# A factorised tower with gathered embeddings: clears between the gathers of GpSimd, and looser waits for them

## The chip, the cores and the metric

The kernel runs on one core of a Trainium2 chip. The metric is the device time of one execution in microseconds. Before the change it is 525.36 us, the median of three runs (524.34 to 526.45). The profile is of one further execution.

## The reference, cut to what matters

There are 32 embedding tables with rows of 64 float32, and 1024 samples. For each sample one row is looked up in every table. Then all 496 pairs of fields are combined by a matrix of their own, and a small network follows:

```
e  = stack([tbl_f[ids[:, f]] for f in range(32)], axis=1)          # 1024 x 32 x 64
z_p = sum((e[:, i] @ W[p]) * e[:, j], axis=-1)  for each pair p = (i, j), i < j     # 1024 x 496
h  = concatenate([z, dense_ctx], axis=1)                           # 1024 x 512
h  = relu(h @ W_top1 + b_top1)                                     # 512 to 512
h  = relu(h @ W_top2 + b_top2)                                     # 512 to 256
y  = h @ W_top3                                                    # 256 to 1
```

## The kernel before, in words

The samples are taken in four quarters of 256, two tiles of 128 each. Fields are taken in pairs: field pair m holds fields 2m and 2m + 1, and m runs from 15 down to 0. All 496 matrices are loaded once, by SP, and stay in SBUF.

**Gathers.** GpSimd (POOL) issues 256 indirect DMAs, numbered through the quarters: four for a field pair in a quarter (two tiles, two fields), 64 a quarter, 128 rows of 256 bytes each (L625). Four more, between gathers 63 and 64, fetch the rows of W_top1 (L614). The rows of a quarter go into one of two buffers, so the gathers of quarters 2 and 3 wait until all work of the quarter two before is multiplied. Each gather also waits until a number of pieces of work has been multiplied; `pieces_before` (L130) gives that number from AHEAD and APART (L113), and for the first field pairs a second limit applies, from the number of pieces that can be made of the fields which lie LAG pairs back:

```
n = int(max((g - AHEAD) * APART, (g - FIRST_AHEAD) * FIRST_APART if g < 4 * FP else 0))
if g // 4 - LAG <= FP:
    n = min(n, WITHIN[max(0, g // 4 - LAG)])
```

**Batches.** When the rows of one or two field pairs have landed, PE transposes them into the PSUM tensor `turned` (L805) and ScalarE (ACT) copies them into X (L720). `make_batches` says which pairs go together: in quarter 0 the list BATCHES, in the others two at a time. The row lists of X and of the gathered rows are both double-buffered by quarter.

**Pieces.** A quarter has 62 pieces of work, 248 in all. A column piece has PE multiply X by matrices, with samples along the free axis (L840, or L853 for the pairs inside a field pair, called own); VectorE (DVE) multiplies the result with X (L672 in two halves for an own piece, L680 where two field pairs share a piece, L684 else), and PE sums it over partitions with a window of ones (L866). A row piece has samples on the partitions (L845); DVE multiplies it with the gathered rows (L692), and the sum over 64 columns is made by ACT in 16 instructions with an accumulator (L737), by DVE (L701), or, after the last gather, by POOL in six additions that halve the width (L642). The result of a projection lies in a ring of three PSUM slots.

**Layers.** When a quarter's sums are complete, they are copied and transposed and the three layers run (L884, L906, L915), in quarters 0 to 2 in steps between the pieces, in the last quarter at the end, after the last sum.

**The order.** All of this is written out ahead by a planner in the program, `Order` (L181 on). It keeps a modelled time for each engine (constants WORK, GATHER, LANDING and others, L49 to L52), and takes the candidate that could begin first; ACT_SLACK, DVE_SLACK, MARGIN and NEAR shift its choices, and X_WAIT and MLP_WAIT say how many pieces at least lie between two batches or two steps of the layers when pieces are ready. The engines then run that order, each waiting on semaphores.

Of the kernel before, what the change touches and what calls it, by code (L numbers as in the profile page):

```python
# [12 lines left out]
P = 128  # L13
# [3 lines left out]
FP = F // 2  # L17
BANK = 512
QB = 256
QUARTERS = B // QB  # L20
# [14 lines left out]
LAG = 2  # L35
# [2 lines left out]
ROW_PRODS = 5  # L38

BATCHES = [2, 2, 2, 1, 1, 1, 1, 2, 2, 2]  # L40

MLP_STAGES = [("zT", 0), ("layer1", 0), ("layer1", 1), ("layer1", 2), ("layer1", 3), ("layer2", 0), ("layer2", 1), ("layer3", 0)]
MLP_APART = 4
X_WAIT, MLP_WAIT = 10, 16


WORK, OWN, SUM, SET, TRANSPOSE, LAYER, SWITCH, RELOAD = 0.85, 1.85, 0.215, 0.15, 0.12, 1.72, 0.1, 0.12
MULTIPLY, ROWSUM_DVE, ROWSUM_ACT, ROWSUM_POOL, COPY, RELU, SIGNAL = 1.23, 1.23, 3.9, 4.8, 0.6, 0.47, 0.12
GATHER_FIRST, GATHER, LANDING, W_FIRST, W_PAIR = 3.5, 1.25, 6.0, 6.0, 0.1  # L49
ACT_SLACK, DVE_SLACK, MARGIN, NEAR, LAST_LEAD, POOL_AFTER = 0.5, 0.6, 1.0, 0.3, 0.1, 4.0  # L50


def first_pair(i):
# [55 lines left out]


GATHERS = 4 * FP * QUARTERS
GROUP, AHEAD, APART, LAG = 1, 32, 0.95, 3
FIRST_AHEAD, FIRST_APART = 16, 0.5  # L113


def first_gather(q, m):
    return 4 * (FP * q + FP - 1 - m)
# [12 lines left out]
def pieces_before(g):  # L130

    if g % GROUP:
        return 0
# [3 lines that stand above are left out]
    return max(0, n)  # L137
# [31 lines left out]
def make_batches():  # L169

    batches = []
    for q in range(QUARTERS):
        m = FP
        for n in BATCHES if q == 0 else [2] * (FP // 2):
            batches.append((q, list(range(m - 1, m - 1 - n, -1))))
            m -= n
    return batches


class Order:  # L180
# [5 lines left out]
    def __init__(self):  # L186
        self.columns, self.rows = make_work()
        self.batches = make_batches()
        self.plan, self.work = [], []
        self.pe = self.dve = self.act = self.pool = self.bank = 0.0  # L190
        self.fill, self.held, self.x_work = None, False, 0
        self.end, self.gathered = [], []
        self.left = [0.0] * RING
        self.column_work, self.row_work, self.waiting = [], [], []
        self.row_end, self.sum_end, self.z_end = {}, {}, {}
        self.sums = self.batch = 0
        self.x_ready = {}
        self.mlp, self.stage, self.mlp_ready, self.mlp_work = 0, 0, 0.0, -99
        self.w_ready, t = {}, W_FIRST
        for m in range(FP - 1, -1, -1):  # L200
            t += (2 * (F - 1 - 2 * m) - 1) * W_PAIR
            self.w_ready[m] = t
# [4 lines left out]
    def landed(self, q, m):  # L207

        last = first_gather(q, m) + 3
        while len(self.gathered) <= last:  # L210
            g = len(self.gathered)
            begin = self.gathered[-1] if g else GATHER_FIRST
            if g == first_gather(1, FP - 1):
                begin += CHUNKS * GATHER
            if g in (first_gather(2, FP - 1), first_gather(3, FP - 1)):
                before = g // (4 * FP) - 2
                if not self.done(before):
                    return None
                begin = max(begin, max(e for e, x in zip(self.end, self.work) if x[1] == before) + SIGNAL)
            n = pieces_before(g)  # L220
            if n > len(self.end):
                return None
            if n:
                begin = max(begin, self.end[n - 1] + SIGNAL)
            self.gathered.append(begin + GATHER)
        return self.gathered[last] + LANDING

    def on_pe(self, what, begin, length):
# [158 lines left out]
    def next(self):  # L387
# [13 lines left out]
        if work and self.fill not in ("sum", "x"):  # L401

            if len(self.work) - self.x_work < X_WAIT and self.batch > len(BATCHES):
                found.pop("x", None)
# [36 lines left out]
def dlrm_tower(nc, dense_ctx, ids, tables, W, W1, b1, W2, b2, W3, w1_index, out):  # L441
    plan, work, batches = make_plan()
    ctx = ExitStack()
    with ctx:
        def sb(name, shape, dt=F32):
            return ctx.enter_context(nc.sbuf_tensor(name, shape, dt))

        def sem(name):
            return ctx.enter_context(nc.semaphore(name))
# [16 lines left out]
        h1 = sb("h1", [P, H1 // P, QB])  # L466
        h2 = sb("h2", [P, H2 // P, QB])
        y = sb("y", [1, QB])
        w1_sb = sb("w1_sb", [P, CHUNKS, H1])
        w2_sb = sb("w2_sb", [P, H1 // P, H2])  # L470
        w3_sb = sb("w3_sb", [P, H2 // P])
# [22 lines left out]
        act_summed = sem("act_summed")  # L494
        pool_summed = sem("pool_summed")
        halved = sem("halved")
        summed = sem("summed")
        z_copied = sem("z_copied")
        layer_summed = sem("layer_summed")
# [41 lines left out]
        for x in work:  # L541
            n = len(columns_before)
# [17 lines left out]
        def z_nat_free(eng, q):  # L560

            if q >= 2:
                eng.wait_ge(transposed, copies["zT", q - 2])
# [36 lines left out]
        @block.gpsimd  # L600
        def _(pool):
            nc.gpsimd.memset(ident[:, :], 0.0).then_inc(ident_zeroed, 1)
            pool.wait_ge(ident_zeroed, 1)
            nc.gpsimd.affine_select(out=ident[:, :], in_=ident[:, :], compare_op=ALU.not_equal, fill=1.0, base=0,
                                    pattern=[[-1, P]], channel_multiplier=1).then_inc(ident_ready, 1)
            pool.wait_ge(ids_loaded, 16)
            for q in range(QUARTERS):
                if q >= 2:

                    pool.wait_ge(multiplied, work_of_quarter[q - 2])  # L610
                if q == 1:
                    pool.wait_ge(index_loaded, 16)
                    for c in range(CHUNKS):
                        pool.indirect_dma_start(  # L614
                            out=w1_sb[:, c, :], out_offset=None, in_=W1,
                            in_offset=bass.IndirectOffsetOnAxis(ap=w1_index_sb[:, c:c + 1], axis=0),
                        ).then_inc(w1_loaded, 16)
                for m in range(FP - 1, -1, -1):
                    for n in range(4):
                        t, f = n // 2, 2 * m + n % 2  # L620
                        before = pieces_before(first_gather(q, m) + n)
                        if before:

                            pool.wait_ge(multiplied, before)
                        pool.indirect_dma_start(  # L625
                            out=rows[:, q % 2 * QT + t, f * D:(f + 1) * D], out_offset=None, in_=tables[f],
                            in_offset=bass.IndirectOffsetOnAxis(ap=ids_sb[:, QT * q + t, f:f + 1], axis=0),
                        ).then_inc(rows_gathered[q % 2][m], 16)

            halvings = 0  # L630
            for what, w in plan:
                if what == "poolsum":
                    x, n = work[w], rows_before[w]
                    pool.wait_ge(multiplied, w + 1)
                    z_nat_free(pool, x[1])
                    column = 16 * ROW_UNITS.index(x[3:5])
                    of = row_products[:, n % ROW_PRODS, :, :].rearrange("p o (j d) -> p (o j) d", d=D)

                    d = D // 2
                    while d:  # L640
                        to = of[:, :, 0:d] if d > 1 else z_nat[:, x[2] % (2 * QT), column:column + 16].unsqueeze(2)
                        ins = nc.gpsimd.tensor_tensor(to, of[:, :, 0:d], of[:, :, d:2 * d], ALU.add)  # L642
                        if d > 1:
                            halvings += 1
                            ins.then_inc(halved, 1)
                            pool.wait_ge(halved, halvings)
                        d //= 2
                    ins.then_inc(pool_summed, 1)
# [314 lines left out]
```

## Time and profile before

| | |
|---|---|
| median of three runs | 525.36 us |
| profiled execution | 529.32 us, of which its span is 527.1 us |
| PE busy | 423.4 us (80%), 2440 matmuls |
| DVE busy | 336.8 us (64%) |
| ACT busy | 339.4 us (64%) |
| POOL busy | 278.3 us (53%) |
| gathers on POOL | 256, 241.6 us busy, 208.5 us idle before them |
| granted TensorE clock, mean | 0.935 |

The span goes from the first to the last instruction; what lies around it makes the difference to the execution's time. Busy shares are averages over the whole span. "Idle before" is the time that an engine stood still ahead of an instruction, and the arrow names what ended it; "issue" means that nothing in the profile explains the wait.

### The profile page before, as it was taken

To read this page: it belongs to the slowest core of one execution; us is meant where nothing else is said; L and a number is where in the kernel's file an instruction comes from. 1 tells how busy PE (TensorE), PEld (TensorE's weight loads), DVE (VectorE), ACT (ScalarE), POOL (GpSimd) and SP (SyncE) were. 2 spreads that over 40 slices of the span, in tenths; PEclk is the share of its full clock that TensorE was granted. 3 is DMA by queue.
4 is the path that set the end of the run, shared out by engine and by line. 5 is a ranking of instruction groups with operands and counts; after the bars stand their busy time and mean duration, and the time that the engine had idled before them with its cause. 6 is when DMAs were issued, how large, how long until landed. Compare 5 with 4: busy or idle time off the path is not lost.

```text
span 527.1 us, 8845 instructions
## 1 busy us (share of the span) xinstructions
PE 423.4 (80%) x2440; PEld 217.2 (41%) x2440; DVE 336.8 (64%) x293; ACT 339.4 (64%) x2511; POOL 278.3 (53%) x326
## 2 busy tenths in 40 slices
PE   0054695977896888798897897999869888999998
PEld 0032243423443434364443443555434343545546
DVE  0013583656666786576867686687866687698870
ACT  0003585767785678775785786676673898589472
POOL 6747365645554554456454655455454555786510
PEclk9997796978889799899999898999989989999999
DMA  7999901131101100101111111111001101000000
GB/s 136 176 165 170 124 17 21 24 90 20 23 17 19 21 16 16 19 16 24 19 21 19 20 21 21 18 21 23 16 18 22 19 18 19 18 2 1 1 1 1
DMA packets 44680, 18.87 MB, mean 36 GB/s; under 512 B 39764, under 2 KB 40280, under 8 KB 44632
## 3 DMA queue, kind: packets, MB, share of 16 engines
q1 hardware_dynamic: 36120, 8.86, 12.8%
q0 software_dynamic: 8512, 9.45, 9.8%
q8 instruction: 20, 0.33, 0.3%
q14 instruction: 28, 0.23, 0.2%
HBM read 18.29 MB, written 0.00 MB: 35 GB/s over the span
## 4 chain that ended last, share of the span: by engine, by line
PE 43%; ACT 18%; issue 13%; another core or an unknown queue 10%; DVE 9%; DMA 3%; POOL 3%; DVEq 0%; ACTq 0%
ACT row_products L737 16%; PE left L840 13%; PE left L845 12%; PE z_sum L866 8%; DVE row_products L692 4%; PE turned L884 3%; POOL rows L625 3%; DMA rows<-in_tbl_dram,ids_sb 2%; PE turned L805 2%; DVE column_products L684 2%; PE left L853 2%; DVE z_nat L701 1%; DVE column_products L672 1%; PE left L884 1%
## 5 line engine op out<-in xcount | busy, mean ns | idle before, releaser
L625 POOL DMA_INDIRECT rows<-in_tbl_dram,ids_sb x256 | 241.6, 944 | 208.5 <-issue 74.9
L737 ACT ACTIVATE row_products<-row_products 128x64 f32<-128x64 f32 x1216 | 291.6, 243 | 36.9 <-issue 24.1
L737 ACT ACTIVATION_READ_ACCUMULATOR row_products<-row_products 128x1 f32 x1216 | 230.7, 190 | 20.3 <-issue 19.6
L684 DVE TENSOR_TENSOR column_products<-left,X 128x1024 f32<-128x1024 f32 x104 | 124.8, 1217 | 99.9 <-PE left L840 53.3
L692 DVE TENSOR_TENSOR row_products<-left,rows 128x1024 f32<-128x1024 f32 x120 | 143.0, 1217 | 54.7 <-PE left L845 20.1
L840 PE MATMUL left<-X,w_sb 64*128 64x256 f32 x960 | 139.6, 418 | 32.6 <-DVE row_products L692 11.5
L845 PE MATMUL left<-w_sb,X 64*128 64x512 f32 x480 | 135.7, 660 | 25.0 <-issue 9.9
L840 PEld LDWEIGHTS left<-X,w_sb 64*128 64x128 f32 x960 | 95.8, 201 | 91.3 <-issue 33.0
L866 PE MATMUL z_sum<-column_products,ones_window 128*32 128x512 f32 x512 | 76.1, 637 | 4.9 <-issue 3.1
L845 PEld LDWEIGHTS left<-w_sb,X 64*128 64x128 f32 x480 | 43.3, 196 | 72.2 <-issue 38.9
L720 ACT ACTIVATE X<-turned 128x512 f32<-128x512 f32 (+1 forms) x34 | 19.2, 565 | 71.8 <-remote 33.0
L805 PE MATMUL turned<-ident,rows 128*128 128x128 f32 x128 | 23.9, 313 | 34.5 <-issue 23.4
L701 DVE TENSOR_REDUCE z_nat<-row_products 128x16 f32<-128x1024 f32 x34 | 40.2, 1209 | 0.1
L866 PEld LDWEIGHTS z_sum<-column_products,ones_window 128*32 128x32 f32 x512 | 16.1, 114 | 53.0 <-issue 40.0
L642 POOL TENSOR_TENSOR row_products<-row_products 128x512 f32<-128x512 f32 (+4 forms) x50 | 30.3, 605 | 13.8 <-DVE row_products L692 10.7
L805 PEld LDWEIGHTS turned<-ident,rows 128*128 128x128 f32 x128 | 15.0, 154 | 53.3 <-issue 53.3
L672 DVE TENSOR_TENSOR column_products<-left,X 64x1024 f32<-64x1024 f32 x16 | 19.5, 1221 | 12.7 <-remote 9.0
L770 ACT ACTIVATE h<-turned,b_sb 128x256 f32<-128x256 f32 x18 | 7.6, 471 | 27.9 <-PE turned L884 14.7
L884 PE MATMUL turned<-z,w_sb 128*128 128x256 f32 x96 | 23.9, 392 | 0.7 <-ACT X L720 0.7
L680 DVE TENSOR_TENSOR column_products<-left,X 128x1024 f32<-128x1024 f32 x16 | 19.5, 1218 | 6.5 <-remote 4.4
L884 PEld LDWEIGHTS turned<-z,w_sb 128*128 128x128 f32 x96 | 17.2, 189 | 9.6 <-issue 7.7
L853 PE MATMUL left<-X,w_sb 64*64 64x256 f32 x128 | 17.6, 403 | 1.2 <-issue 1.2
(30 smaller groups left out, 78.6 us busy)
## 6 DMA issues: line engine op xcount, KB each, us to landing
rows<-in_tbl_dram,ids_sb POOLq DMA_INDIRECT x256
w_sb<-in_W_top_dram SPq DMA_DIRECT2D x1, 512.0 KB
w_sb<-in_L_rec_W_dram SPq DMA_DIRECT2D x1, 496.0 KB
w_sb<-in_L_rec_W_dram SPq DMA_DIRECT2D x1, 480.0 KB
w_sb<-in_L_rec_W_dram SPq DMA_DIRECT2D x1, 464.0 KB
w_sb<-in_L_rec_W_dram SPq DMA_DIRECT2D x1, 448.0 KB
w_sb<-in_L_rec_W_dram SPq DMA_DIRECT2D x1, 432.0 KB
w_sb<-in_L_rec_W_dram SPq DMA_DIRECT2D x1, 416.0 KB
```

The costliest lines, as they stand in the source:

```text
L625: pool.indirect_dma_start(out=rows[:, q % 2 * QT + t, f * D:(f + 1) * D], out_offset=None, in_=tables[f], in_offset=bass.IndirectOffsetOnA ...
L642: ins = nc.gpsimd.tensor_tensor(to, of[:, :, 0:d], of[:, :, d:2 * d], ALU.add)
L684: nc.vector.tensor_tensor(to, of, X[:, n:n + 2, :].rearrange("p g b -> p (g b)").unsqueeze(1).to_broadcast([P, 2, BANK]), ALU.mult).then_i ...
L692: nc.vector.tensor_tensor(row_products[:, n % ROW_PRODS, :, :], left[:, s, :, :], rows[:, t:t + 1, 2 * D * c:2 * D * (c + 4)].to_broadcast ...
L701: nc.vector.tensor_reduce(z_nat[:, x[2] % (2 * QT), column:column + 16], row_products[:, n % ROW_PRODS, :, :].rearrange("p o (j d) -> p (o ...
L737: ins = nc.scalar.activation(product, product, ACT.Copy, accum_out=z_nat[:, tile, column:column + 1])
L805: ins = nc.tensor.transpose(turned[:, column:column + P], rows[:, q % 2 * QT + t, 2 * D * m:2 * D * (m + 1)], ident[:, :])
L840: ins = nc.tensor.matmul(left[:, s, odd, QB * g:QB * (g + 1)], weights(odd, m, k, 2), X[D * odd:D * odd + D, q % 2 * FP + m, :], start=Tru ...
L845: ins = nc.tensor.matmul(left[:, s, odd, :], X[D * odd:D * odd + D, q % 2 * FP + m, P * t:P * (t + 1)], weights(odd, m, c, 8), start=True, ...
L853: ins = nc.tensor.matmul(left[to, s, g // 2, g % 2 * QB:(g % 2 + 1) * QB], w_sb[part, w_base(m) + 1, :], X[part, q % 2 * FP + m, :], start ...
L866: nc.tensor.matmul(z_sum[32 * r:32 * r + 32, :], ones_window[:, 30 - 2 * t:62 - 2 * t], column_products[:, v // 2 % COLUMN_PRODS, v % 2, : ...
L884: ins = nc.tensor.matmul(bank, w1_sb[:, c, n * P:(n + 1) * P], z[:, c, :], start=(begins and c == chunks[0]), stop=(ends and c == chunks[-1]))
```

## The change

From gather 24 on, POOL clears a scratch tensor of 128 x 400 float32 ahead of every gather of embedding rows and waits for the clear on a semaphore, after its wait for pieces. The four gathers of W_top1's rows get no clear. The planner counts 1.65 us for such a gather where it counted 1.25. The waits for pieces are looser: the number is now the gather's own less 48, where it was 0.95 of the gather's number less 32; the limits in the first quarter stay. In the last quarter the batches are three of two field pairs and then ten of one. Four of the planner's constants and both spacings change, and with them the order as a whole.

```diff
 BATCHES = [2, 2, 2, 1, 1, 1, 1, 2, 2, 2]
+LAST_BATCHES = [2, 2, 2] + 10 * [1]
...
-X_WAIT, MLP_WAIT = 10, 16
+X_WAIT, MLP_WAIT = 12, 12
...
-ACT_SLACK, DVE_SLACK, MARGIN, NEAR, LAST_LEAD, POOL_AFTER = 0.5, 0.6, 1.0, 0.3, 0.1, 4.0
+ACT_SLACK, DVE_SLACK, MARGIN, NEAR, LAST_LEAD, POOL_AFTER = 0.5, 0.8, 0.6, 0.5, 0.1, 4.0
...
-GROUP, AHEAD, APART, LAG = 1, 32, 0.95, 3
+GROUP, AHEAD, APART, LAG = 1, 48, 1.0, 3
...
+PAUSED, PAUSE, PITCH = 24, 400, 1.65
...
-        for n in BATCHES if q == 0 else [2] * (FP // 2):
+        for n in BATCHES if q == 0 else LAST_BATCHES if q == QUARTERS - 1 else [2] * (FP // 2):
...
-            self.gathered.append(begin + GATHER)
+            self.gathered.append(begin + (GATHER if g < PAUSED else PITCH))
...
+        pause = sb("pause", [P, PAUSE])
...
+        paused = sem("paused")
...
                         if before:
 
                             pool.wait_ge(multiplied, before)
+                        if first_gather(q, m) + n >= PAUSED:
+                            nc.gpsimd.memset(pause[:, :], 0.0).then_inc(paused, 1)
+                            pool.wait_ge(paused, first_gather(q, m) + n - PAUSED + 1)
                         pool.indirect_dma_start(
```

## Rows read from the trace of the kernel before

**Rows 1.** By stretch: length, busy PE, PEld, DVE, ACT, POOL, granted clock, DMA, GB/s.

```profile
38.49:104.80 66.31, 47.99 (x263) 22.62 (x263) 37.75 (x32) 38.79 (x281) 38.01 (x41) 0.82 0.53 73
104.80:455.58 350.78, 300.95 (x1767) 151.31 (x1765) 248.01 (x214) 251.41 (x1889) 183.62 (x195) 0.94 0.12 22
455.58:511.64 56.06, 53.83 (x324) 28.30 (x322) 49.60 (x43) 42.78 (x330) 33.19 (x61) 1.00 0.01 2
```

**Rows 2.** Timeline, 360 to 372 us: start, length, engine, what, idle before and releaser.

```profile
360.82 0.94 POOL L625 DMA_INDIRECT rows<-in_tbl_dram,ids_sb  x1 [3.22 <-DVE row_products L692]
...
366.55 0.20 ACT L737 ACTIVATION_READ_ACCUMULATOR row_products<-row_products 128x1 f32 x1 [0.40 <-issue]
367.08 0.94 POOL L625 DMA_INDIRECT rows<-in_tbl_dram,ids_sb  x1 [0.30 <-issue]
367.28 0.20 ACT L737 ACTIVATION_READ_ACCUMULATOR row_products<-row_products 128x1 f32 x1 [0.38 <-issue]
...
369.46 0.26 ACT L737 ACTIVATE row_products<-row_products 128x64 f32<-128x64 f32 x1 [0.51 <-issue]
369.67 1.23 DVE L684 TENSOR_TENSOR column_products<-left,X 128x1024 f32<-128x1024 f32 x1 [3.75 <-PE left L840]
...
371.16 0.94 POOL L625 DMA_INDIRECT rows<-in_tbl_dram,ids_sb  x1 [3.14 <-DVE column_products L684]
```

**Rows 3.** Waits of ACT: who waited for whom, us in total, times, longest.

```profile
ACT row_products L737 <- issue: 43.7, 90, 3.5
```

**Rows 4.** Timeline of POOL and of DVE, 0 to 60 us.

```profile
3.46 1.10 POOL L625 DMA_INDIRECT rows<-in_tbl_dram,ids_sb  x1 [1.99 <-DMA ids_sb<-in_ids_dram]
...
32.32 0.94 POOL L625 DMA_INDIRECT rows<-in_tbl_dram,ids_sb  x1 [0.30 <-issue]
36.99 1.23 DVE L684 TENSOR_TENSOR column_products<-left,X 128x1024 f32<-128x1024 f32 x1 [35.83 <-PE left L840]
38.49 0.94 POOL L625 DMA_INDIRECT rows<-in_tbl_dram,ids_sb  x1 [5.23 <-issue]
...
55.99 2.36 DVE L684 TENSOR_TENSOR column_products<-left,X 128x1024 f32<-128x1024 f32 x2 [8.68 <-remote]
```

**Rows 5.** POOL: timeline at the last gather, then instruction groups with mean ns.

```profile
455.58 0.94 POOL L625 DMA_INDIRECT rows<-in_tbl_dram,ids_sb  x1 [1.51 <-issue]
456.55 3.34 POOL L642 TENSOR_TENSOR row_products<-row_products 128x512 f32<-128x512 f32 x5
...
L642 POOL TENSOR_TENSOR row_products<-row_products 128x512 f32<-128x512 f32 x10 | 12.7, 1269 | 10.7 <-DVE row_products L692 10.7
L602 POOL MEMSET ident<- 128x128 f32 x1 | 0.2, 204 | 0.3 <-POOLq L947 0.3
L947 POOL MEMSET const-float32-0.0<- 128x1 f32 x1 | 0.1, 98 | 0.2 <-issue 0.2
```

**Rows 6.** DVE's groups: until 104.8 us (first two), from 455.58 us on (four).

```profile
L692 DVE TENSOR_TENSOR row_products<-left,rows 128x1024 f32<-128x1024 f32 x14 | 16.7, 1218 | 10.1 <-issue 5.2 <-PE left L840 3.1 <-PE left L845 1.8
L684 DVE TENSOR_TENSOR column_products<-left,X 128x1024 f32<-128x1024 f32 x12 | 14.4, 1220 | 50.0 <-PE left L840 35.8 <-remote 14.0
...
L692 DVE TENSOR_TENSOR row_products<-left,rows 128x1024 f32<-128x1024 f32 x21 | 24.9, 1216 | 3.7 <-PE left L845 3.6
L684 DVE TENSOR_TENSOR column_products<-left,X 128x1024 f32<-128x1024 f32 x13 | 15.7, 1214 | 0.6 <-PE left L840 0.6
L672 DVE TENSOR_TENSOR column_products<-left,X 64x1024 f32<-64x1024 f32 x2 | 2.4, 1221 | 0.7 <-PE left L853 0.6
L680 DVE TENSOR_TENSOR column_products<-left,X 128x1024 f32<-128x1024 f32 x2 | 2.4, 1219 | 1.7 <-remote 1.7
```

**Rows 7.** Timeline: the last batch's transposes and their copy, DVE's last multiplies.

```profile
467.29 0.66 PE L805 MATMUL turned<-ident,rows 128*128 128x128 f32 x4
468.91 0.58 ACT L720 ACTIVATE X<-turned 128x512 f32<-128x512 f32 x1
...
509.29 2.35 DVE L684 TENSOR_TENSOR column_products<-left,X 128x1024 f32<-128x1024 f32 x2 [0.64 <-PE left L840]
```

## The prediction

> **What bounds the kernel now.** I read the busy time by stretch first, then the timeline of POOL, then ACT and DVE beside it. [rows 1] shows three regimes. In the last stretch before the closing layers, where no gather is issued any more, PE is busy 53.83 of 56.06 us at a granted clock of 1.00. In the long middle, with gathers all the time, it is busy 300.95 of 350.78 us (86%) at 0.94; in the first quarter 47.99 of 66.31 us (72%) at 0.82. So PE bounds the kernel only where no gathers run, and the question is what idles it elsewhere.
>
> [rows 2] shows it. Six gathers start 1.25 us apart, (367.08 - 360.82) / 5. Around the last two every engine begins to crawl: ACT, in a chain of instructions that depend on nothing but each other, starts one only every 0.73 us (366.55, 367.28) and still pauses 0.51 us before the one at 369.46, "issue" being named; the multiply of DVE at 369.67 comes after 3.75 us of idling. The next gather, at 371.16, waited for work that this crawl held up. [rows 3] has ACT alone: 43.7 us in 90 such pauses. The crawl follows runs of gathers, and its end lies at a fixed price per gather: 24 gathers from 3.46, the first multiply 33.5 us later (1.40 each); 12 from 38.49, the next multiply at 55.99, 17.5 us later (1.46 each) [rows 4]; 6 from 360.82, free at 369.67, 8.85 us later (1.48 each). I read this as something that all engines need and that a gather holds for about 1.45 us while POOL issues one every 1.25; the backlog stalls everyone until it is drained. What that something is these rows don't show.
>
> **The pause: the pitch.** The change puts a clear of 128x400 and a wait for it ahead of each of the gathers 24 to 255. A gather takes 0.94 us; the next POOL instruction can start 0.03 us after it (455.58 + 0.94 to 456.55) [rows 5]. Clears: 98 ns for one column, 204 ns for 128, so 0.83 ns a column and 0.43 us for 400. From the end of what releases a gather to its start: 0.27 us (36.99 + 1.23 to 38.49, [rows 4]). The pitch is 0.94 + 0.03 + 0.43 + 0.27 = 1.67 us; I take 1.70, for gathers that still wait for a piece now and then. Bounds: if the clear hid in the 0.30 us that now lie between two gathers, 0.94 + 0.56 = 1.50; if a clear cost per column what an add costs (1269 ns for 512 columns), 0.99 us and a pitch of 2.23. I stay near the clears, as they are the same operation. Any pitch over 1.48 is slower than the drain, so no backlog builds and the crawl should go. The bytes that the clears write to SBUF I cost at nothing: beside POOL's ten sums in the last stretch DVE's multiplies take 1216 and 1214 ns, beside gathers 1218 and 1220 [rows 6].
>
> **The gather chain.** Gathers 0 to 23 are unchanged, and 24 still waits for the first multiply: 38.49. Then 39 pitches to gather 63, four steps of 1.25 for the gathers of W_top1's rows, which get no pause, a pitch to gather 64 and 191 more to the last: 38.49 + 5.0 + 231 x 1.70 = 436.2, against 455.58 now. The looser waits let it run: gather 64 asks for 16 finished pieces where it asked for 30, gather 132 for 84 (95), gather 255 for 207 (211). For the first 13 field pairs the limit by fields is as before. What queues behind a pausing POOL is only later gathers and the ten sums after them, and who waits for gathers is PE's transposes; SP's queue is not touched.
>
> Can the pieces keep up? Before 104.8, 14 + 12 multiplies of the two largest groups have begun [rows 6], with 3 more in the half-size and mixed lines: 29 of 248, and I leave it at that. The 37 pieces after the last gather (21 + 13 + 2 + 2/2, [rows 6]) took 511.64 - 455.58, 1.515 us each, sums and layers included. From 104.8 to 436.2, 226 - 29 = 197 pieces need 298 us of the 331 available. So it is now the gathers that are late: they become the pace (1.70 x 64/62 = 1.75 us a piece), and PE idles a little everywhere instead of much in places.
>
> **The end.** Before, 37 pieces were left at the last gather, since its wait allowed it at 211. A PE that keeps up leaves fewer: at least the 16 pieces that need one of the last two field pairs, at most 248 - 207 = 41. I take 22: the transposes of the last batch ran at 467.29, 11.7 us after the last gather [rows 7], and some six pieces of older fields (9 us) will fill what landing and transposing then take, with the second-last pair no longer held back for the last. So 22 x 1.515 = 33.3 us, and then the closing part as it is, 527.1 - 511.64 = 15.5. Five more batches cost at most five copies more at 0.58 [rows 7], 3 us, beside work that waits for gathers: nothing. The loosened spacing and slacks of the written order (24 layer steps, each able to expose or to hide one copy of 0.58) I take as 0, between -14 and +14 us.
>
> **The sum.** 436.2 + 33.3 + 15.5 = 485.0 us of span, against 527.1. The profiled execution took 529.32, 2.2 more than its span, and the median of the runs is 525.36, 0.9925 of it: (485.0 + 2.2) x 0.9925 = 483.6, say **484 us**.
>
> **Rivals.**
> *Slower: the pause is dearer than a clear.* Place: POOL between two gathers. Every 0.1 us of pitch moves the last gather by 23.1 us. With 48.8 us behind it the span comes out as before at 38.49 + 5.0 + 231p = 478.3, p = 1.88: from there the kernel is slower. At 2.23 the last gather is at 558.6, the end at 607.4, time 605. For: no row shows a clear between gathers, and a wait of POOL on its own clear each time. Against: both clears of the trace.
> *The crawl isn't one of backlog.* If each gather holds the engines up for a fixed time however spaced, the pieces go on at 1.92 us each ((511.64 - 38.22) / 247), no gather is the limit at 1.70, and nothing is gained: 525. Against: the crawl of [rows 2] begins only with the fifth gather of its run.
> *PE on its slower clock.* If PE waits for gathers all the time, its clock may stay at the 0.82 of the first quarter: 1.515 / 0.82 = 1.85 us a piece, 29 + 331 / 1.85 = 208 pieces at the last gather, 40 x 1.85 = 74 us more: 525.7 of span, 524. Against: in [rows 1] the clock goes with the busy share, and a slower PE is a busier one here. The Trainium skill says of this (page "TensorE: Matmul & The Clock Gate", section "HAM oscillation — how this bites in real kernels") that waits for data that recur between short groups of matmuls throw the array back to the slow one of its two clocks, 1.2 GHz instead of 2.4, every time; [rows 1] agrees as far as the share of time at full clock is least where PE idles most.
> *Quicker: the clear hides.* At 1.50 the gathers no longer limit; PE does: 104.8 + 219 x 1.515 + 15.5 = 452 of span, 451.
>
> **How the numbers follow.** Forecast 0.64 (its own range 466 to 503: pitches of 1.65 to 1.76 give 472 to 497, and four pieces fewer or more left at the last gather move that by 6); quicker 0.10; between, at 503 to 521, an order that wastes part of it, 0.07; no backlog 0.07 and slow clock 0.05, both within 0.5% or just beside it; dearer pause 0.07. About 0.5% (2.6 us) is what a measurement of this kernel tells from no change. Faster 0.64 + 0.10 + 0.07 = 0.81; same 0.11; slower 0.08. The range goes from 450, where most of the quicker case lies, to 521, which takes in the case between: some 0.8.
>
> **What would show it.** POOL: 232 clears of about 0.43 us, gathers 1.67 to 1.75 us apart, the last at 425 to 445. ACT's pauses at "issue" down from 43.7 us to under 15. DVE's count of pieces at the last gather between 207 and 232. PE's clock in the middle at least 0.94, its idle time put down to gathers. The prediction is wrong if the crawl stays at this pitch, if the pitch is over 1.8, or if pieces rather than gathers are late in the middle.

## The result, and the profile after

The changed kernel takes 489.3 us, the median of eight runs (488.54 to 490.3); the kernel before, run beside it, took 526.04 (524.34 to 532.57). The ratio is 0.9306, with a 95% interval of 0.9287 to 0.9325. The profiled execution took 489.38 us, with a span of 487.6.

By stretch, cut as in [rows 1]: from gather 24 to the end of quarter 0's rows, to the last gather, to the last multiply, and the closing layers. The columns are length, busy PE, PEld, DVE, ACT and POOL with counts, granted clock, DMA share, GB/s.

```profile
39.03:104.80 65.77, 54.67 (x324) 25.60 (x328) 49.26 (x44) 46.83 (x372) 55.18 (x79) 0.90 0.50 70
104.80:439.73 334.93, 295.52 (x1820) 159.49 (x1814) 260.90 (x226) 247.06 (x1912) 270.94 (x389) 0.94 0.12 23
439.73:472.15 32.42, 30.99 (x204) 16.44 (x204) 28.26 (x25) 27.98 (x225) 20.22 (x37) 1.00 0.02 3
472.15:487.60 15.45, 13.20 (x68) 9.57 (x60) 0.01 (x1) 4.18 (x9) 0.00 (x0) 1.00 0.01 1
```

The middle is 16 us shorter and the stretch behind the last gather 24 us shorter, 32.42 where it was 56.06. PE does more in the first stretch (324 matmul records where there were 263, at 0.90 where it was 0.82), a little more in the middle, and so has less left at the end.

The timeline of POOL shows the pace of the gathers, at their start and at their end (start, length, what, idle before and releaser).

```profile
38.32 0.43 POOL L633 MEMSET pause<- 128x400 f32 x1 [5.01 <-issue]
39.03 0.95 POOL L635 DMA_INDIRECT rows<-in_tbl_dram,ids_sb  x1 [0.27 <-POOL pause L633]
39.98 0.45 POOL L633 MEMSET pause<- 128x400 f32 x1
40.70 0.95 POOL L635 DMA_INDIRECT rows<-in_tbl_dram,ids_sb  x1 [0.27 <-POOL pause L633]
...
434.44 0.95 POOL L635 DMA_INDIRECT rows<-in_tbl_dram,ids_sb  x1 [0.27 <-POOL pause L633]
435.39 0.45 POOL L633 MEMSET pause<- 128x400 f32 x1
436.39 0.95 POOL L635 DMA_INDIRECT rows<-in_tbl_dram,ids_sb  x1 [0.56 <-POOL pause L633]
...
439.73 0.95 POOL L635 DMA_INDIRECT rows<-in_tbl_dram,ids_sb  x1 [0.27 <-POOL pause L633]
440.70 3.35 POOL L652 TENSOR_TENSOR row_products<-row_products 128x512 f32<-128x512 f32 x5
```

A gather, its successor's clear and the 0.27 us behind the clear make a pitch of 1.67 us (39.03 to 40.70). From gather 109 on every fourth gather comes 0.29 us later still (0.56 where the others have 0.27). The last gather starts at 439.73, where it started at 455.58 [rows 5].

Next the waits: who waited for whom, us in total, times, longest. The first row answers to [rows 3].

```profile
ACT row_products L747 <- issue: 4.0, 2, 2.6
...
POOL rows L635 <- POOL pause L633: 72.6, 229, 0.6
...
POOL pause L633 <- issue: 5.0, 1, 5.0
...
POOL rows L635 <- DVE column_products L694: 0.3, 1, 0.3
```

The 90 unexplained pauses of ACT's sums, 43.7 us, are down to two of 4.0 us together. And 229 of the 232 paced gathers were released by their own clear. That alone doesn't show that pieces are there in time, as the wait for pieces stands ahead of the clear; the row of the clears does. POOL stood still ahead of one clear only, that of gather 24, for 5.0 us; the one gather put down to DVE came 0.3 us behind its clear, like the rest. So from there on the gather chain runs at its own pace, and pieces are not what it waits for.

### The profile page after: what moved, and what is told of

Read it like the earlier page. It is cut to its first block, busy times and chain, and to the rows that moved or that the text cites. A ratio compares the mean times of both kernels' runs of the same rounds, so it can differ in the third digit from the quotient of the medians.

```text
span 487.6 us, 9067 instructions
## 1 busy us (share of the span) xinstructions
PE 402.7 (83%) x2440; PEld 216.9 (44%) x2440; DVE 340.4 (70%) x297; ACT 328.5 (67%) x2516; POOL 370.3 (76%) x534
## 4 chain that ended last, share of the span: by engine, by line
PE 60%; POOL 15%; issue 13%; DVE 6%; DMA 2%; ACT 2%; another core or an unknown queue 1%; DVEq 0%; ACTq 0%
PE left L855 19%; PE left L850 17%; POOL rows L635 11%; PE z_sum L876 10%; PE turned L894 5%; POOL pause L633 3%; PE turned L815 3%; DVE row_products L702 3%; PE turned L916 2%; PE left L863 2%; DMA rows<-in_tbl_dram,ids_sb 2%; DVE column_products L694 2%; PE left L894 1%; ACT X L730 1%
## 5 line engine op out<-in xcount | busy, mean ns | idle before, releaser
L855 PE MATMUL left<-w_sb,X 64*128 64x512 f32 x480 | 130.8, 652 | 13.8 <-ACT X L730 6.8
L850 PE MATMUL left<-X,w_sb 64*128 64x256 f32 x960 | 132.8, 409 | 9.2 <-DVE column_products L694 3.4
L633 POOL MEMSET pause<- 128x400 f32 x232 | 103.3, 445 | 5.2 <-issue 5.0
L815 PE MATMUL turned<-ident,rows 128*128 128x128 f32 x128 | 25.2, 317 | 58.8 <-issue 29.0
L855 PEld LDWEIGHTS left<-w_sb,X 64*128 64x128 f32 x480 | 46.1, 199 | 59.9 <-issue 40.4
L876 PE MATMUL z_sum<-column_products,ones_window 128*32 128x512 f32 x512 | 66.0, 633 | 0.0
L711 DVE TENSOR_REDUCE z_nat<-row_products 128x16 f32<-128x1024 f32 x38 | 45.2, 1209 | 0.1
L876 PEld LDWEIGHTS z_sum<-column_products,ones_window 128*32 128x32 f32 x512 | 13.9, 113 | 36.4 <-issue 29.1
L652 POOL TENSOR_TENSOR row_products<-row_products 128x512 f32<-128x512 f32 (+4 forms) x30 | 18.1, 605 | 4.3 <-DVE row_products L702 2.4
```

Of the source, the lines that this page charges most:

```text
L633: nc.gpsimd.memset(pause[:, :], 0.0).then_inc(paused, 1)
L711: nc.vector.tensor_reduce(z_nat[:, x[2] % (2 * QT), column:column + 16], row_products[:, n % ROW_PRODS, :, :].rearrange("p o (j d) -> p (o ...
L815: ins = nc.tensor.transpose(turned[:, column:column + P], rows[:, q % 2 * QT + t, 2 * D * m:2 * D * (m + 1)], ident[:, :])
L850: ins = nc.tensor.matmul(left[:, s, odd, QB * g:QB * (g + 1)], weights(odd, m, k, 2), X[D * odd:D * odd + D, q % 2 * FP + m, :], start=Tru ...
L855: ins = nc.tensor.matmul(left[:, s, odd, :], X[D * odd:D * odd + D, q % 2 * FP + m, P * t:P * (t + 1)], weights(odd, m, c, 8), start=True, ...
L876: nc.tensor.matmul(z_sum[32 * r:32 * r + 32, :], ones_window[:, 30 - 2 * t:62 - 2 * t], column_products[:, v // 2 % COLUMN_PRODS, v % 2, : ...
```

## Experiments

Three groups of runs, each group on one chip with its own runs of the kernel before. That kernel took 527.0, 519.4 and 519.2 us in the three, so times of different groups are compared by their ratios too.

**What part of the change does it: e1, e2, e8, e10, e11.**

The clears alone, put into the kernel before, with its order, waits and constants as they were:

```diff
+PAUSED, PAUSE = 24, 400
...
+                        if first_gather(q, m) + n >= PAUSED:
+                            nc.gpsimd.memset(pause[:, :], 0.0).then_inc(paused, 1)
+                            pool.wait_ge(paused, first_gather(q, m) + n - PAUSED + 1)
```

> The kernel before with one edit: the clear and its wait ahead of gathers 24 to 255. Order, waits for pieces and batches are those of before. Theory (spacing ends the backlog that stalls all engines, and the chain of gathers then sets the pace): ACT's pauses at issue fall from 43.7 us to under 5, gathers 1.67 us apart, and most of the gain is here: 489 to 502 us. Rival (the new order and the looser waits bring the gain): 515 us or more, with pauses still there.

Measured: 511.94 us, ratio 0.9737 (0.9694 to 0.9779); between the two expectations. By stretch, with the last gather at 439.36 and the last multiply ending at 492.9:

```profile
104.80:439.36 334.56, 286.69 (x1772) 152.21 (x1772) 246.86 (x213) 241.65 (x1874) 270.73 (x388) 0.93 0.11 23
439.36:445.00 5.64, 3.10 (x12) 1.91 (x12) 0.94 (x1) 1.99 (x14) 5.22 (x8) 0.50 0.05 11
445.00:465.00 20.00, 18.18 (x82) 8.30 (x84) 13.48 (x13) 12.82 (x102) 15.14 (x31) 0.80 0.00 1
465.00:492.90 27.90, 26.80 (x182) 14.48 (x180) 25.19 (x22) 19.23 (x150) 12.71 (x24) 1.00 0.01 2
```

The gathers gain all that the changed kernel gains: 439.36 against 439.73. What is missing is behind them: 53.5 us to the last multiply where the changed kernel needs 32.4. The timelines of PE and DVE show where:

```profile
441.89 1.09 PE L811 MATMUL turned<-ident,rows 128*128 128x128 f32 x4 [7.16 <-issue]
...
444.06 1.23 DVE L698 TENSOR_TENSOR row_products<-left,rows 128x1024 f32<-128x1024 f32 x1 [9.47 <-POOL z_nat L648]
```

The order was written for gathers 1.25 us apart. With gathers 1.67 apart its transposes stand too early in PE's queue, so PE idles for 7.16 us, and its sums stand on a POOL that is still gathering, so DVE idles for 9.47. The granted clock behind that is 0.50 (1.2 GHz) and then 0.80, where the changed kernel has 1.00. It agrees with the Trainium skill (page "TensorE: Matmul & The Clock Gate", section "HAM oscillation — how this bites in real kernels"), by which waits for data between short groups of matmuls send the array back to the slower of its two clocks.

The rest alone, the changed kernel without its clears:

```diff
-                        if first_gather(q, m) + n >= PAUSED:
-                            nc.gpsimd.memset(pause[:, :], 0.0).then_inc(paused, 1)
-                            pool.wait_ge(paused, first_gather(q, m) + n - PAUSED + 1)
```

> The changed kernel without the clears and their wait; order, batches and looser waits stay. Theory of the backlog: runs of gathers 1.25 us apart return, ACT's pauses at issue are 30 us or more again, 512 to 535 us. Rival (order and waits): 485 to 495 us.

Measured: 543.31 us, ratio 1.0314 (1.0255 to 1.0373): slower than before, beyond the expectation's upper end. In the waits, ACT's unexplained pauses are back, in one row that stood at 4.0 above:

```profile
ACT row_products L744 <- issue: 52.9, 85, 9.5
```

Without the clears the other edits together cost 3%. The order counts on gathers that come when planned; that the crawl breaks this plan is the likely reason, not a measured one.

The waits for pieces as they were, all else as changed:

```diff
-                        before = pieces_before(first_gather(q, m) + n)
+                        g = first_gather(q, m) + n
+                        before = int(max((g - 32) * 0.95, (g - FIRST_AHEAD) * FIRST_APART if g < 4 * FP else 0))
+                        before = max(0, min(before, WITHIN[max(0, g // 4 - LAG)]) if g // 4 - LAG <= FP else before)
```

> The changed kernel with the order as it is, but the gathers wait for pieces by the numbers of before (0.95 of the gather's number less 32). In the changed kernel 47 pieces are done at gather 72 where the old number asks for 38, 88 at gather 120 (83), 147 at 180 (140), 209 at 240 (197). Theory: the old waits don't bind, 488 to 491 us. Rival (the looser waits carry part of the gain): 495 us or more.

Measured: 489.8 us (489.65 to 490.96), the changed kernel's time. The looser waits at run time give nothing: pieces are never late enough for either limit to bind.

The clears, and the planner told of the pitch, in the kernel before; spacings, slacks, batches and waits as they were:

```diff
+PAUSED, PAUSE, PITCH = 24, 400, 1.65
...
-            self.gathered.append(begin + GATHER)
+            self.gathered.append(begin + (GATHER if g < PAUSED else PITCH))
...
+                        if first_gather(q, m) + n >= PAUSED:
+                            nc.gpsimd.memset(pause[:, :], 0.0).then_inc(paused, 1)
+                            pool.wait_ge(paused, first_gather(q, m) + n - PAUSED + 1)
```

> The kernel before with the clears, and the planner told of their pitch (1.65 from gather 24 on); waits, batches, spacing and slacks of before. With the clears alone the pauses of ACT were gone and the last gather began at 439.36 us, as in the changed kernel, but DVE then stood 9.47 us for a row sum that the order had given to POOL while POOL still gathered. Theory (an order written for the wrong pitch is the missing 22 us): 488 to 496 us, that wait gone. Rival (the batches of single pairs and the new slacks and spacing bring it): 504 us or more.

Measured: 498.67 us, ratio 0.9591 (0.9531 to 0.9651), between the two expectations. The last gather starts at 440.93, 1.6 us later than in e1, and the wait of 9.47 us is gone: none of DVE's between 425 and 475 us is over 3.4. Telling the planner of the pitch is worth 13.3 us by the times (511.94 to 498.67), 7.7 by the ratios (0.0146 of 526).

The changed kernel with the last quarter's rows transposed two field pairs at a time, as in quarters 1 and 2:

```diff
-        for n in BATCHES if q == 0 else LAST_BATCHES if q == QUARTERS - 1 else [2] * (FP // 2):
+        for n in BATCHES if q == 0 else [2] * (FP // 2):
```

> The changed kernel with the last quarter's fields transposed two pairs at a time again, order planned anew for it. Theory: the second-last pair waits for four more gathers, 6.7 us, of which PE fills part with older pieces: 491 to 497 us. Rival (no effect, since 23 pieces are left at the last gather anyway): 488 to 490 us.

Measured: 494.04 us, ratio 0.9505 (0.9446 to 0.9564). Against the changed kernel the single batches are worth 4.7 us by the times, 10 by the ratios; against e10, of the same group, the new spacings, slacks and waits are worth 4.6.

**What a dearer pause costs: e5.** The clear of 640 columns instead of 400, the plan unchanged (PAUSE = 640).

> The changed kernel with 640 columns cleared instead of 400, same order. A clear grows by 240 x 0.87 ns = 0.21 us, the pitch to 1.88, which the prediction named as the point of no gain. Theory (the chain of gathers sets the pace): 231 x 0.21 = 48 us later, 533 to 540 us. Rival (PE and its order set the pace and the gathers have slack): under 515 us.

Measured: 536.82 us (536.72 to 537.14), ratio 1.0328, inside the theory's 533 to 540. POOL's groups (busy us, mean ns):

```profile
L633 POOL MEMSET pause<- 128x640 f32 x232 | 149.7, 645 | 5.1 <-issue 4.9
```

and its timeline at the end:

```profile
484.01 0.95 POOL L635 DMA_INDIRECT rows<-in_tbl_dram,ids_sb  x1 [0.27 <-POOL pause L633]
484.96 0.65 POOL L633 MEMSET pause<- 128x640 f32 x1
485.87 0.95 POOL L635 DMA_INDIRECT rows<-in_tbl_dram,ids_sb  x1 [0.27 <-POOL pause L633]
```

The pitch is 1.86 (1.91 in the mean, as every fourth gather is later here too), the last gather 46.1 us later, the end of the span 47.5 later: where gathers are this far apart they set the time, one for one. Had PE been the limit at 1.67, part of the 46 us would have vanished in slack.

**What kind of pause it takes: e3, e7, e13, e15.**

Five clears ahead of every eighth gather instead of one ahead of each. Nearly as much pause was meant, in lumps; five clears turned out to take 2.41 us, so eight gathers 1.25 us apart come to 1.55 us each, not to the 1.66 expected:

```diff
-                        if first_gather(q, m) + n >= PAUSED:
-                            nc.gpsimd.memset(pause[:, :], 0.0).then_inc(paused, 1)
-                            pool.wait_ge(paused, first_gather(q, m) + n - PAUSED + 1)
+                        g = first_gather(q, m) + n - PAUSED
+                        if g >= 0 and g % 8 == 0:
+                            for i in range(5):
+                                nc.gpsimd.memset(pause[:, :], 0.0).then_inc(paused, 1)
+                                pool.wait_ge(paused, g // 8 * 5 + i + 1)
```

> The changed kernel with the clears bunched: five clears of 400 columns ahead of every eighth gather, none ahead of the other seven. The mean pitch stays near 1.66 us (8 x 1.25 and about 3.3 us of clears), but eight gathers stand 1.25 us apart. Theory of the backlog: at 1.45 us of drain a run of eight leaves 8 x 0.20 = 1.6 us of backlog at its end, as the runs of six to ten did before; ACT's pauses come back in part, 10 to 35 us, and the time is 495 to 515 us. Rival (only the mean rate of gathers counts, or the clears themselves): no pauses, 487 to 492 us.

Measured: 558.82 us, ratio 1.0606 (1.0523 to 1.069). The pauses are as expected,

```profile
ACT row_products L749 <- issue: 26.7, 57, 1.2
```

but the time is 44 us above the expectation's upper end, and slower than with no clears at all. Pauses in lumps don't do what spread pauses do, and the smaller sum of them is not the reason: e7, next, has the same order and a pitch of 1.49, and takes 494.48. Until 104.8 us PE is as idle as in the kernel before (from 38 us on busy 48.45 of 66.80, at a granted clock of 0.82), and on to 300 us it is busy 153.54 of 195.20 at 0.86. What makes the loss larger than the 26.7 us of ACT's pauses stays open.

The smallest clear, two of a single column each, the plan unchanged:

```diff
-                            nc.gpsimd.memset(pause[:, :], 0.0).then_inc(paused, 1)
-                            pool.wait_ge(paused, first_gather(q, m) + n - PAUSED + 1)
+                            for i in range(2):
+                                nc.gpsimd.memset(pause[:, 0:1], 0.0).then_inc(paused, 1)
+                                pool.wait_ge(paused, 2 * (first_gather(q, m) + n - PAUSED) + i + 1)
```

> The changed kernel with two clears of a single column and a wait for each ahead of a gather, instead of one clear of 400: estimated pitch 0.95 + 0.10 + 0.24 + 0.10 + 0.27 = 1.66 us, with next to nothing written to SBUF. Theory (only the distance between gathers counts): no pauses of ACT, the time goes by the pitch, 2.3 us for each 0.01 us off 1.667, so 485 to 493 us. Rival (the clears' writes cost the other engines something): over 3 us faster than the pitch says.

Measured: 494.48 us, ratio 0.9466 (0.9374 to 0.9559). The pitch came out at 1.49, not the 1.66 that was meant, as the two clears together take 0.27 and only one gap of 0.27 lies behind them. So it became a test of another thing, a shorter pitch in an order written for 1.65. POOL's timeline at its end:

```profile
420.37 0.95 POOL L636 DMA_INDIRECT rows<-in_tbl_dram,ids_sb  x1 [0.27 <-issue]
444.17 3.33 POOL L653 TENSOR_TENSOR row_products<-row_products 128x512 f32<-128x512 f32 x5 [22.85 <-DVE row_products L703]
```

The gathers end 19 us earlier than in the changed kernel, and then POOL waits 22.85 us for work that the order places later. By the ratios (0.9466 against 0.9306) it is slower than the changed kernel.

A clear of 60 columns, the plan unchanged (PAUSE = 60): the question is at which pitch the crawl comes back.

> The changed kernel with 60 columns cleared: pitch about 0.95 + 0.15 + 0.27 = 1.37 us, under the drain of 1.40 to 1.48, same order. Theory of the backlog: 0.03 to 0.1 us a gather pile up and long runs bring ACT's pauses back, 10 to 45 us; 485 to 520 us. Rival (any pause between two gathers is enough, whatever its length): no pauses, under 480 us.

Measured: 521.7 us, ratio 1.0019 (0.9969 to 1.007), just above the theory's 520. The clear takes 160 ns, the pitch is 1.38, and the crawl is back:

```profile
ACT row_products L747 <- issue: 24.6, 24, 10.0
```

It is back in one stretch only, where 35 gathers run from 73.0 to 119.6 us without a break, the four unpaced ones of W_top1 among them. PE is busy 22.86 of the 50 us from 80 to 130, where the changed kernel has 45.02; 9.3 us of its idling lie between 80 and 100, and W_top1's gathers begin at 100.6. After 130 us the order holds the gathers back for pieces (1.74 us each from gather 109 on, the mean of the changed kernel), and PE is busy for 274 us up to the last gather, where the changed kernel has 275. So those 22 us of PE's work are missing at the end: 40 pieces are left at the last gather (439.65), not 23. At 1.49 (e7) the row has 10.9 us, most of it at 106 to 124 us, behind W_top1's gathers; at 1.67 it has 4.0. The price of a gather thus lies over 1.38 and not much over 1.49, as far as one stretch of a run can show it, and that fits the 1.40 to 1.48 of [rows 2, 4].

Half of each gather's rows, in the kernel before (64 rows instead of 128; the other 64 stay at zero, so half the samples are left out):

```diff
-                            out=rows[:, q % 2 * QT + t, f * D:(f + 1) * D], out_offset=None, in_=tables[f],
-                            in_offset=bass.IndirectOffsetOnAxis(ap=ids_sb[:, QT * q + t, f:f + 1], axis=0),
+                            out=rows[0:D, q % 2 * QT + t, f * D:(f + 1) * D], out_offset=None, in_=tables[f],
+                            in_offset=bass.IndirectOffsetOnAxis(ap=ids_sb[0:D, QT * q + t, f:f + 1], axis=0),
```

> The kernel before, with gathers of 64 rows instead of 128: the other half of each tile is zero, so that part of the computation is left out. As many gathers, half the rows. If the drain is a price per row, it falls to some 0.73 us a gather and the pauses of ACT go (under 5 us), 470 to 500 us. If it is a price per gather, the pauses stay as they are or grow, as POOL issues a smaller gather sooner: 25 us and more, 515 to 545 us.

Measured: 522.68 us, ratio 1.0048 (0.9998 to 1.0097), gathers of 0.91 us at a pitch of 1.21, and

```profile
ACT row_products L739 <- issue: 41.2, 89, 1.2
```

against 43.7, 90, 3.5 [rows 3]. The first multiply, behind the same 24 gathers, begins at 35.83 us (36.99 before). Half the rows and half the bytes leave the crawl nearly as it was: its price goes by the gather, not by the row or the byte. Which resource it is, no run here shows.

**Better versions: e6, e14.** A clear of 200 columns, with the planner told a pitch of 1.48:

```diff
-PAUSED, PAUSE, PITCH = 24, 400, 1.65
+PAUSED, PAUSE, PITCH = 24, 200, 1.48
```

> The changed kernel with 200 columns cleared and the planner told 1.48: pitch 0.95 + 0.27 + 0.27 = 1.49 us, just above the drain of 1.40 to 1.48 a gather. Theory (backlog only below the drain, gathers set the pace): no pauses of ACT, the last gather 231 x 0.18 = 41 us earlier if nothing else is late, PE the next limit: 450 to 472 us. Rival (the drain is slower than read, or needs more distance): pauses of 10 us and more again, 475 to 505 us.

Measured: 472.6 us (470.41 to 473.3), ratio 0.9079 (0.9016 to 0.9143): the fastest of all, ahead of both kernels, though just above its expectation. By stretch, in the middle and from just ahead of the last gather on:

```profile
94.00:404.00 310.00, 282.09 (x1778) 147.59 (x1780) 257.60 (x224) 246.32 (x1894) 244.81 (x396) 0.98 0.13 26
404.00:456.00 52.00, 50.55 (x328) 27.06 (x328) 42.47 (x37) 45.49 (x362) 24.14 (x45) 1.00 0.01 3
```

The pitch is 1.50, 1.56 in the mean. The last gather starts at 404.75, 35 us earlier than in the changed kernel, but 35 pieces are then left, not 23, and the span ends 16.4 us earlier. PE is busy for 91% of the middle at 0.98, so at this pitch the bound begins to pass from POOL to PE. e7 has about the same pitch and is some 20 us slower: the gain of the shorter pitch needs an order written for it.

The same clear also ahead of the four gathers of W_top1, and a planned pitch of 1.56:

```diff
-PAUSED, PAUSE, PITCH = 24, 400, 1.65
+PAUSED, PAUSE, PITCH = 24, 200, 1.56
...
+                        nc.gpsimd.memset(pause[:, :], 0.0).then_inc(paused, 1)
+                        pool.wait_ge(paused, 4 * FP - PAUSED + c + 1)
```

> The kernel with 200 columns cleared (472.6 us in its own runs), with a clear ahead of the four gathers of W_top1's rows too, and the planner told 1.56, the mean that was measured there. The pauses that were left there stood right behind those four gathers, 105 to 112 us, some 3 us of ACT. Theory: they go, 465 to 472 us. Rival (they came from the pitch of 1.50 as such): 472 to 478 us.

Measured: 475.9 us (474.14 to 477.51), ratio 0.9115. ACT's unexplained pauses are gone altogether, from 6.2 us in e6, and nothing is gained by it; the new order has ACT's sums wait 25.3 us for DVE where e6 had 10.8. The time lies in the rival's range although the pauses went as the theory said. As the pitch in the plan and so the order changed too, this does not show what those last pauses cost by themselves.

## Why the prediction was right, and which of its steps were not

**The pitch: right.** 1.70 was taken; the measured one is 1.67 for three gathers of four and 1.96 for the fourth from gather 109 on, (439.73 - 39.03 - 5.0) / 231 = 1.713 in the mean. A clear takes 0.445 us (0.43 forecast) and lies wholly on the path; neither bound was near. The forecast's "gathers that still wait for a piece" is the wrong reason for the 0.03 that it added: none of the paced gathers behind the first waits for one. That 1.70 lies so near the mean of 1.713 is luck: the delay of every fourth gather, which no row of before showed, made up for waits that did not come. POOL's groups after:

```profile
L635 POOL DMA_INDIRECT rows<-in_tbl_dram,ids_sb x256 | 243.2, 950 | 82.5 <-POOL pause L633 72.6 <-issue 7.5 <-DMA ids_sb<-in_ids_dram 2.0
L633 POOL MEMSET pause<- 128x400 f32 x232 | 103.3, 445 | 5.2 <-issue 5.0
```

**The chain: right to 3.5 us.** The last gather was forecast at 436.2 and starts at 439.73. The clear of gather 24 itself delays the chain by 0.54 (39.03 for 38.49), the mean pitch gives the other 3.0. That the looser waits "let it run" is wrong: e8 has the old ones, and the same time.

**The crawl: right in its mechanism, as far as it was named.** ACT's pauses fell to 4.0 us, under the 15 that were forecast. e13 and e7 place the return of the crawl between 1.38 and 1.49, which is what a fixed price per gather of 1.40 to 1.48 asks for; e15 adds that it is not a price per row. What a gather holds, the prediction left open, and it still is.

**Gathers as the pace: right for the time, not for PE's idling.** e5 shows that the gathers set the time. But what stands ahead of PE's idle time in the middle (39.4 us) is only partly a gather by the waits, here from 104.8 to 439.7 us:

```profile
PE turned L815 <- issue: 15.3, 4, 5.4
PE left L855 <- ACT X L730: 6.8, 9, 0.8
PE turned L815 <- DMA rows<-in_tbl_dram,ids_sb: 3.8, 2, 3.4
```

Of it 15.3 us are put down to "issue" ahead of transposes, which have only rows and a free buffer to wait for, and 3.8 to rows by name; the remainder is spread over copies and multiplies. PE's clock was forecast at 0.94 or more and is 0.94.

**The pieces.** 29 were counted as begun at 104.8 us, the number of the kernel before; in the changed kernel DVE's groups give 19 + 17 + 3 + 2/2 = 40. The error has no effect as long as gathers are the pace.

**The end: right in size.** 22 pieces at 1.515 were forecast, 33.3 us. DVE's groups from the last gather on show 11 + 10 + 2/2 + 1 = 23:

```profile
L702 DVE TENSOR_TENSOR row_products<-left,rows 128x1024 f32<-128x1024 f32 x11 | 13.3, 1215 | 3.5 <-POOL z_nat L652 1.8 <-PE left L855 1.7
L694 DVE TENSOR_TENSOR column_products<-left,X 128x1024 f32<-128x1024 f32 x10 | 12.1, 1214 | 0.6 <-PE left L850 0.6
L682 DVE TENSOR_TENSOR column_products<-left,X 64x1024 f32<-64x1024 f32 x2 | 2.4, 1215 | 0.0
L690 DVE TENSOR_TENSOR column_products<-left,X 128x1024 f32<-128x1024 f32 x1 | 1.2, 1214 | 0.0
```

They took 32.42 us, 1.41 each, with the closing part at 15.45 (15.5 forecast): one piece more, at 0.1 us less each, and the two misses offset. DVE's multiplies are no slower beside the clears, as was costed.

**The order at nothing: wrong.** "Spacing and slacks as 0, between -14 and +14" was the step that failed. The pieces' number at the end was reached only because the order was rewritten: e1, with the clears and the old order, reaches the last gather at the same time and has 30 pieces left (17 + 11 + 2/2 + 1), with the sums of POOL in their way; it ends 22.6 us later than the changed kernel. Of that the pitch in the plan gives 8 to 13, the single batches 5 to 10 and the spacings and slacks the 4.6 that e10 and e11 leave. So a forecast that took the end of the changed order from PE's pace alone had the right sum, and ascribed to the clears what the plan gives. No row gave a price for the order, and with the old one (e1) the time is 22.6 us longer, more than the 14 that were allowed for; that the 0 did no harm is in part luck.

**The sum and the factor.** 439.73 + 32.42 + 15.45 = 487.6 us of span, where 485.0 was forecast: 2.6 us of the miss of 5.3. The other half is the factor 0.9925 from the profiled execution to the median: this kernel's profiled execution (489.38) stands at its median (489.3). It was a scatter of the kernel before, whose runs spread over 8 us, and not a property to carry over.

**The rivals.** *A dearer pause*: its mechanism is real (e5 is slower than before at a mean pitch of 1.91; the break-even was worked out at 1.88), its price was not there. *No backlog* fell with the pauses. *PE on its slower clock*: the granted clock of the middle is 0.94 with PE busy for 88% of it, where the rival's time needed 0.82; in e5, at 82% busy, it is 0.90, so the tendency is there and small. *The clear hides* did not happen; but e6 ran at nearly the pitch that it assumed, 1.50 and 1.56 in the mean, and took 472.6 where it said 451: PE is not the whole bound there, as its 282.09 us of 310 show.

## What to carry to other kernels

Where an engine issues small indirect transfers one behind the other and everything else slows down a few of them later, work out the price of each from the length of the runs and the end of the stall, and issue them no faster than that; a wait that costs the issuing engine time can pay for itself. Spread the pause over all of them, not in lumps, and find the shortest that still drains (here 1.50 us of pitch, with an order written for it, beat 1.67 by 17 us by the times, 12 by the ratios). Then write the order for the new pace: the pause alone gave 15 us of the 37, the order that counts on it the other 22, and that order without the pause lost 16.

## What the runs showed that was not expected

- The stall goes by the gather: 64 rows instead of 128 leave it at 41.2 us (43.7 before). Its resource stays open.
- From gather 109 on every fourth paced gather starts 0.29 us later (0.56 instead of 0.27 us behind its clear), in e1, e5, e6, e7 and e10 too; 37 times 0.29 is 10.7 us of gather chain whose cause no run shows.
- Two clears of one column, each waited for, take 0.27 us together with a single gap of 0.27 behind them; so the gap belongs to the gather that follows a wait, not to each wait.
- The kernel before took 527.0 us on one chip, 519.4 and 519.2 on two others. The changed kernel's own time on those two is not measured, so whether the crawl makes the difference stays open.
